# Two graph-attention layers on one core: layer 0 written out group by group, its int-to-bf16 conversions spread over 118 chunks, and the steps between the layers put in another order

## The edit

Five things are changed; the computation stays the same.

1. **Layer 0 is written out.** All 16 groups stand one after the other on VectorE, ScalarE and TensorE, without loops or registers. GpSimd and SyncE are as before.
2. **Conversions are spread.** The 456 conversions left are dealt over chunks 0 to 117 (`SPREAD_OVER` = 118), so that a chunk has 4 or 3 of them; `words_at` copies a row tile's words two chunks after its last conversion.
3. **Sign tiles.** In layer 0 VectorE makes one tile in three of four chunks (before: one of two), one in every chunk of groups 13 and 14, two in every chunk of group 15: 110 in place of 72, and ScalarE 914 in place of 952. In layer 1 VectorE makes none in the first four chunks of group 0.
4. **The check of the flag** moves in both layers: on VectorE from behind `plant` to the place where it waits for ScalarE's exponentials, on ScalarE behind these exponentials, on TensorE behind the sums for the seeds.
5. **Between the layers**: two quarters are centred ahead of the finishing of group 15 and the third within it; ScalarE squares them there; the last quarter is centred ahead of the third part of `take_wh`. The eleven steps of `plant` are dealt between the splits of Wh.

```diff
+    PREPARED = GSTEPS + 24
+    SPREAD_OVER = GROUPS * CHUNKS[0] - 10
...
-    def steps_at(c, limit):
-
-        return [s for s in range(AHEAD + c * PACE, AHEAD + (c + 1) * PACE) if s < limit]
+    def chunk_of(s):
+
+        return (s - PREPARED) * SPREAD_OVER // (TILES * STEPS - PREPARED)
+
+    def steps_at(g, c):
+
+        return [s for s in range(PREPARED, TILES * STEPS) if chunk_of(s) == g * CHUNKS[0] + c]
...
     def own_tiles(L, g, c):
 
         if L == 1:
-            return int(c % 4 != 3)
-        return int(c % 2 == 1 or (isinstance(g, int) and g >= GROUPS - 2))
+            return int(c % 4 != 3 and not (isinstance(g, int) and g == 0 and c < 4))
+        if g == GROUPS - 1:
+            return 2
+        return int(c % 4 != 0 or g >= GROUPS - 3)
...
                 nc.vector.tensor_tensor(zc[:, 3, :], zc[:, 1, :], newton[:, :], ALU.subtract).then_inc(exp_in, 1)
+                when_unsafe(dve, L, lambda: general(L))
                 dve.wait_ge(exp_ready, L + 1)
...
                             nc.vector.tensor_tensor(parts[e][:, t, 1, 0:F], rest[:, e, k, :, :], parts[e][:, t, 0, 0:F],
                                                     ALU.subtract).then_inc(parts_ready[e], 1)
-
-                if L == 0:
-                    for i in range(SPLITS // 2):
-                        split(i)
-                else:
-                    with dve.Fori(0, SPLITS // 2) as i:
-                        split(i)
-                plant(L)
+                            if i > 0 and i * 4 + k * 2 + e - 4 < 9:
+                                plant(L, i * 4 + k * 2 + e - 4)
+
+                for i in range(SPLITS // 2):
+                    split(i)
...
             prepare(0)
-            when_unsafe(dve, 0, lambda: general(0))
-            group(0, 0, ALL, True)
-            with dve.Fori(1, GROUPS - 2) as g:
-                group(0, g, ALL, False)
-            group(0, GROUPS - 2, GSTEPS, False)
-            group(0, GROUPS - 1, 0, False)
-            for step in range(8):
+            for g in range(GROUPS):
+                group(0, g, g == 0)
+            centre(1, 0)
+            centre(1, 1)
+            for step in range(5):
                 finish(0, GROUPS - 1, step)
-            normalise(1, 0)
+            centre(1, 2)
+            for step in (6, 5, 7):
+                finish(0, GROUPS - 1, step)
+            for q in range(EARLY):
+                spread_of(1, q)
+            variance(1, 0)
             invert_std(1, 0)
-            with dve.Fori(0, EARLY) as i:
+            for i in range(EARLY - 1):
                 take_wh(1, i)
-            normalise(1, 1)
+            centre(1, EARLY)
+            take_wh(1, EARLY - 1)
+            spread_of(1, EARLY)
+            variance(1, 1)
             invert_std(1, 1)
             take_wh(1, EARLY)
             prepare(1)
-            when_unsafe(dve, 1, lambda: general(1))
...
+            square_of(1, 0)
+            square_of(1, 1)
             tanh(0, GROUPS - 1)
-            normalise(1, 0)
-            rectify(1, 0, EARLY * QB)
-            normalise(1, 1)
+            square_of(1, 2)
+            root(1, 0)
+            rectify(1, 0, (EARLY - 1) * QB)
+            square_of(1, EARLY)
+            rectify(1, (EARLY - 1) * QB, EARLY * QB)
+            root(1, 1)
             rectify(1, EARLY * QB, GROUPS)
```

More of the change, by code:

```diff
@@ L111, in own_up_to @@
     def own_up_to(L, g, c):
[L113 to L120, removed]
+        if L == 0:
+            return sum(own_tiles(0, h, k) > 0 for h in range(g + 1) for k in range(c + 1 if h == g else CHUNKS[0]))
@@ L122, in chunk @@
+        here = sum(own_tiles(1, g, k) for k in range(c + 1))
+        start = own_up_to(0, GROUPS - 1, CHUNKS[0] - 1)
+        if isinstance(g, int) and g == 0:
+            return start + here
+        first, usual = [sum(own_tiles(1, h, k) for k in range(CHUNKS[1])) for h in range(2)]
+        return (g - 1) * usual + (start + first + here)
     def chunk(L, g, c):
@@ L481, in store_words, with square_of, root @@
                                ).then_inc(stored, 1)
-            def normalise(L, span):
+            def square_of(L, q):
+                act.wait_ge(centred, 4 * L + q + 1)
+                if L == 1 and q >= 2:
+                    act.wait_ge(var_sums, 4 * L + q - 1)
+                nc.scalar.activation(square[L][q], xall[L][:, q * QT:(q + 1) * QT, :], ACT.Square
+                                     ).then_inc(squared, 1)
+            def root(L, span):
                 q0, q1 = SPANS[L][span]
                 t = slice(q0 * QT, q1 * QT)
[L486 to L491, removed]
                 act.wait_ge(var_ready, L + span + 1)
@@ L707, in convert, with centre @@
                                         ALU.is_gt).then_inc(conv, 1)
-            def normalise(L, span):
-                q0, q1 = SPANS[L][span]
[L713 to L730, removed]
+            def centre(L, q):
+                t = slice(q * QT, (q + 1) * QT)
+                dve.wait_ge(x_in[q], 16 * (L + 1))
+                link(nc.vector.tensor_reduce(mean[:, t], xall[L][:, t, :], AX.X, ALU.add))
+                link(nc.vector.tensor_scalar(mean[:, t], mean[:, t], -1.0 / F, None, ALU.mult))
+                nc.vector.tensor_tensor(xall[L][:, t, :], xall[L][:, t, :],
+                                        mean[:, t].unsqueeze(2).to_broadcast((P, QT, F)),
+                                        ALU.add).then_inc(centred, 1)
@@ L731, in normalise, with spread_of, variance @@
+            def spread_of(L, q):
+                t = slice(q * QT, (q + 1) * QT)
+                dve.wait_ge(squared, 4 * L + q + 1)
+                nc.vector.tensor_reduce(var[:, t], square[L][q], AX.X, ALU.add).then_inc(var_sums, 1)
+            def variance(L, span):
+                q0, q1 = SPANS[L][span]
+                t = slice(q0 * QT, q1 * QT)
                 dve.wait_ge(var_sums, 4 * L + q1)
-                t = slice(q0 * QT, q1 * QT)
                 nc.vector.tensor_scalar(var[:, t], var[:, t], 1.0 / F, EPS, ALU.mult, ALU.add).then_inc(var_ready, 1)
-                if L == 0:
-                    for s in range(4):
-                        convert(0, s)
@@ L1030, in finish_between, with group @@
                         finish(1, g, 7)
-            def group(L, g, limit, first):
+            def group(L, g, first):
                 if L == 0:
@@ L1047, in _ @@
             constants()
-            normalise(0, 0)
+            centre(0, 0)
+            centre(0, 1)
+            spread_of(0, 0)
+            centre(0, 2)
+            spread_of(0, 1)
+            centre(0, 3)
+            spread_of(0, 2)
+            spread_of(0, 3)
+            variance(0, 0)
+            for s in range(4):
+                convert(0, s)
             invert_std(0, 0)
@@ L1154, in prepare @@
                 ins.then_inc(whmean_mm, 1)
+                when_unsafe(pe, L, lambda: general(L))
                 if L == 0:
-                    for s in range(28, GSTEPS + AHEAD):
+                    for s in range(28, PREPARED):
                         pack(0, s)
@@ L1226, in _ @@
                     prepare(1)
-                    when_unsafe(pe, 1, lambda: general(1))
                 for e in range(2):
@@ L1231, in _ @@
                 if L == 0:
[L1232 to L1235 removed]
+                    for g in range(GROUPS):
+                        group(0, g)
                 else:
                     with pe.Fori(0, LGROUPS[1] // 2) as h:
[L1238 to L1239 removed]
+                        group(1, h * 2, 0)
+                        group(1, h * 2 + 1, 1)
 _INS = ["x", "adj", "L0_gnn_W", "L0_gnn_a", "L1_gnn_W", "L1_gnn_a"]
```

116 lines of the change are left out of this document (52 added, 64 removed).

## The program it belongs to

```python
h = jnp.maximum(_layernorm(x, axis=-1), 0.0)          # x: (8192, 64)
Wh = h @ W
e = leaky_relu((Wh @ a1)[:, None] + (Wh @ a2)[None, :], 0.2)
scores = jnp.where(adj > 0, e, NEG_INF)               # adj: (8192, 8192) int32
attention = jax.nn.softmax(scores, axis=1)
x = x + elu(attention @ Wh)                           # layer 0, then the same for layer 1
```

## The kernel as it stood

| | us |
|---|---|
| median of 3 executions | 1401.1 (1397.12 to 1417.13) |
| the profiled execution | 1393.29 |
| its span, first to last instruction | 1391.6 |
| prologue, to the first mask of layer 0 | 0 to 114.3 |
| layer 0, first to last mask | 114.3 to 783.0 |
| last mask of layer 0 to first mask of layer 1 | 783.0 to 867.9 |
| layer 1 | 867.9 to 1391.6 |

### One profiled run, no edit

How to read it: one execution, slowest core, us unless ns; L and a number is a source line. 1 busy time by engine, 2 the same in 40 slices (tenths; PEclk the granted TensorE clock), 3 DMA queues, 4 the chain that set the end, 5 groups by cost and what they waited for, 6 DMA issues and landing times.

```text
span 1391.6 us, 52932 instructions
## 1 busy us (share of the span) xinstructions
PE 1154.9 (83%) x20824; PEld 1121.6 (81%) x20824; DVE 1231.1 (88%) x2210; ACT 1188.9 (85%) x1826; POOL 312.8 (22%) x520
## 2 busy tenths in 40 slices
PE   2726989888898998998898660999899989999996
PEld 2525989888888898898898540999899989999996
DVE  6787889988999898999897778989899999998996
ACT  2346999999899999999999536799899989998995
POOL 2342454444444444444420000000000000000000
PEclk9857999999999999999999875999999999999998
DMA  9998999999999999999972100000101010110000
GB/s 157 168 209 148 212 198 208 212 211 189 211 204 212 211 210 211 209 211 211 210 142 55 27 2 32 2 25 2 33 2 32 2 33 8 27 33 2 17 2 24
DMA packets 128133, 157.09 MB, mean 113 GB/s; under 512 B 59280, under 2 KB 59408, under 8 KB 128016
## 3 DMA queue, kind: packets, MB, share of 16 engines
q0 software_dynamic: 73728, 134.25, 52.3%
q1 hardware_dynamic: 54288, 21.11, 6.9%
HBM read 285.25 MB, written 4.26 MB: 208 GB/s over the span
## 4 chain that ended last, share of the span: by engine, by line
PE 33%; issue 24%; DVE 19%; ACT 15%; DMA 8%; ACTq 1%; DVEq 1%; POOL 1%; POOLq 0%; SPq 0%
PE psum L1210 30%; ACT toggle L558 11%; DMA stream<-in_adj_dram 6%; DVE work L933 5%; DVE work L969 3%; DVE toggle L964 3%; ACT stream L575 2%; DVE stream L706 2%; PE psum L1105 2%; DVE toggle L946 1%; PE psum L1191 1%; DMA x_scratch<-y_tile 1%; ACT sums L575 1%; DVE work L813 1%; POOL stream L643 0%
## 5 line engine op out<-in xcount | busy, mean ns | idle before, releaser
L1210 PE MATMUL psum<-parts_d,toggle 128*128 128x130 f16 x8192 | 983.3, 223 | 40.6 <-DVE work L969 40.4
L1210 PE MATMUL psum<-parts_g,work 128*128 128x130 f16 x8192 | 983.1, 222 | 0.0
L1210 PEld LDWEIGHTS psum<-parts_d,toggle 128*128 128x128 fp8e4 x8192 | 804.7, 98 | 45.7 <-issue 45.3
L1210 PEld LDWEIGHTS psum<-parts_g,work 128*128 128x128 fp8e4 x8192 | 811.1, 99 | 5.6 <-issue 2.3
L558 ACT ACTIVATE toggle<-s_row,steep_d 128x512 uint8 (+1 forms) x952 | 590.8, 724 | 1.2 <-issue 0.2
L558 ACT ACTIVATE toggle<-stream,steep_d 128x1024 uint8<-128x1024 f32 x416 | 440.7, 1158 | 38.4 <-PE psum L1210 37.7
L643 POOL DMA_DIRECT2D stream<-in_adj_dram x512 | 311.5, 610 | 382.7 <-DVE stream L706 320.5
L964 DVE TENSOR_TENSOR toggle<-work,toggle 128x1024 int32<-128x1024 int32 x256 | 312.3, 1220 | 62.2 <-ACT toggle L558 59.2
L969 DVE TENSOR_TENSOR work<-work,toggle 128x1024 int32<-128x1024 int32 x256 | 311.7, 1218 | 0.7
L706 DVE TENSOR_SCALAR stream<-stream 128x1024 bf16<-128x1024 bf16 x512 | 201.8, 421 | 38.2 <-DMA stream<-in_adj_dram 30.9
L1105 PE MATMUL psum<-pack_w,stream 128*128 128x8 bf16 x4096 | 132.5, 166 | 73.4 <-DVE stream L706 68.6
(11 more groups left out here) (121 smaller groups left out, 361.7 us busy)
## 6 DMA issues: line engine op xcount, KB each, us to landing
stream<-in_adj_dram POOLq DMA_DIRECT2D x512, 256.0 KB, 7.6
s_row<-s_scratch SPq DMA_DIRECT2D x16, 256.0 KB, 6.1
stream<-s_scratch SPq DMA_DIRECT2D x8, 512.0 KB, 4.3
toggle<-in_x_dram SPq DMA_DIRECT2D x4, 512.0 KB, 6.9
x_tile<-in_x_dram SPq DMA_DIRECT2D x16, 128.0 KB, 10.6
x_scratch<-y_tile SPq DMA_DIRECT2D x16, 128.0 KB, 9.5
stream<-x_scratch SPq DMA_DIRECT2D x4, 512.0 KB, 5.4
stream<-x_scratch SPq DMA_DIRECT2D x8, 256.0 KB, 4.5
```

The source lines that it names most:

```text
L1210: ins = nc.tensor.matmul(psum[:, bank, COLS[third]:COLS[third + 1]], mask.bitcast(FP8), parts[e][:, t, :, :].rearrange("p k h -> p (k h)") ...
```

## Timing with the edit

Run time went down by 1.2%.

The changed kernel takes 1380.8 us (1377.6 to 1382.5), the kernel before 1399.1 on the same chip: a ratio of 0.988, interval 0.984 to 0.993, so some 16 us faster, less than the 28 us that count as a clear difference. The ratio leaves out one slow execution of the kernel before (1417.1 us); the median of its other three is 1397.1. The prediction was 1379 us, range 1359 to 1402. The profiled execution spans 1380.8 us, 10.8 less than before.

| stretch | before, us | after, us | difference | predicted |
|---|---|---|---|---|
| up to the first mask of layer 0 | 114.3 | 106.3 | -8.0 | -9 |
| from there to the last conversion | 605.8 | 628.6 | +22.8 | +16 |
| from there to the end of layer 0's last mask | 62.9 | 41.7 | -21.2 | -21 |
| from there to the first mask of layer 1 | 84.9 | 77.9 | -7.0 | -8 |
| layer 1 | 523.7 | 526.2 | +2.5 | 0 |

The account below looks back on a forecast made before the run. The prediction took the full stream of adjacency loads to bound layer 0, with ScalarE close behind. Its terms summed as -9 - 21 + 16 - 8 = -22 us, giving 1379 us on the median's scale, range 1359 to 1402.

Parts of the forecast that it names:

- Term 1: Start of layer 0's stream: with the check moved, unpacking and loads begin earlier; gain 9 us, bounds 4 and 11.
- Term 2: Layer 0 after the last conversion: 10 chunks remain in place of 14, 42 us for 63; gain 21, bounds 17 and 23.
- Term 3: Layer 0's earlier groups: each loses 2 of ScalarE's sign tiles, which shortens nothing while the stream bounds; 0 us.
- Term 4: Layer 0's written-out code: 90 new instruction blocks beside a full stream, 0.18 us each; 16 us lost, bounds 7 and 38.
- Free fetching: Rival for layer 0: instruction blocks cost the stream nothing, so -38 us, 1363; chance 28%.
- the dear case: Rival for layer 0: each block takes a DMA engine's time, 80 us added to the stream, +42, 1443; chance 7%.
- Term 5: Between the layers: centrings, check, seeds and a sign tile moved into waits or removed; gain 8 us, bounds 4 and 10.
- Term 6: Layer 1, group 0: three tiles of 0.75 us less on VectorE; taken as 0, at best 2.
- The rival in which the checks don't get cheaper: Moved checks only stand elsewhere, the stop at 61 us breaks the stream; -12 us, 1389; chance 15%.

Follow-up runs that it names:

- half_load: The changed kernel with half the rows in each adjacency load of GpSimd's loop: 0.9652 of the kernel before, 32 us below the changed kernel.
- half_conv: The changed kernel with conversions of half the width after the first 56: 0.9855 of the kernel before, 4 us below the changed kernel.
- check_late: The changed kernel with the check back behind the preparation in both layers, on all three engines: 0.9883 of the kernel before.
- check_late_l0: The changed kernel with the check back behind the preparation in layer 0 alone, on another chip: 1379.0 us.
- loop_new: The changed kernel with the kernel before's loops and four conversions to a chunk in layer 0: 1379.5 us, 0.9879 of the kernel before.
- spread114: The changed kernel with its conversions dealt over 114 chunks, four to each, instead of 118: 1386.8 us, 0.9947 of the kernel before.
- unroll_pe: The kernel before with only TensorE's loop of layer 0 written out: 1.0069 of the kernel before, +9.6 us.
- packets: The kernel before with 98 copies of 16 KB by SyncE that nothing in layer 0 waits for: 1.0042 of the kernel before, +5.9 us.
- pe_loop116: The changed kernel with TensorE's layer 0 groups in a loop, four packings to a chunk, conversions over 116 chunks: 1384.6 us, 0.991 of the kernel before.
- after_again: The changed kernel itself, unaltered, run again on the same chip as check_late_l0: 1380.5 us.

## Review

### Why the prediction held, and which of its steps did not

**The bound.** Right that the loads set the pace (half_load -32, half_conv -4 us). Incomplete in that the stream was called full and the chunks in it free: VectorE waited more for ScalarE than for loads, and with half the bytes 118 chunks still need 596 us. Two bounds lay close together.

**Term 1, start, -9.** The events came where they were put: unpacking at 103.32, the first load at 107.08. The loads under way covered the stop at the moved check, as foreseen: at 75 us 35 conversions had started, as many as before. The stop took 6.32 us where I had 5.36 with the wait of 0.95 for the exponentials inside it. But most of the term, the check's part, is worth nothing in the end (check_late equal, check_late_l0 1.5 us faster): of 5.2 us of lead half a microsecond reaches the last conversion. That is the step that failed: an earlier start was counted at the end of the stream without asking whether the stream would keep it. Why it doesn't stays open. VectorE's waits for TensorE's packing and ScalarE's tiles in the first groups were seen, not tried. Against them as the whole cause stands loop_new, whose lead lasted in the one execution that was profiled; so written-out code or spreading may be what gives it back, and the check back in loop_new was not run.

**Term 2, tail, -21.** 41.7 us for the predicted 42, group 15 in 31.6 for 33. Its silent half was wrong: that the stream gets no longer by holding four chunks more. By spread114 it gets 7.5 us longer in the trace, and the net gain is 6.3 us by the medians.

**Term 3, ScalarE's tiles, 0.** Only seen: VectorE's waits for sign tiles fell from 24.9 to 8.8 us and those for loads rose from 14.1 to 21.5. It wasn't tried alone.

**Term 4, blocks, +16.** That blocks cost time beside a full stream is right, the size was off: 0.12 us a block instead of 0.18, so +10 for the 83 new ones by unroll_pe, within the bounds. The 0.18 was the excess of one window of 24.7 us, laid on its four large blocks alone although two small ones stand there too. Free fetching falls (0.08 is the interval's lower end, and that is the price of the bytes alone), and so does the dear case, which began at 0.42. Where the price arises stays open: loads are slower, and TensorE itself stands on "issue" for 12 to 21 us, with a full stream only. My prediction had the first way alone. No run parted the two, since packets went in pieces and pe_loop116 made new waits. Of the rule in the Trainium skill (Runtime: NRT & Kernel Launch, section on instruction fetch mechanics) that crossing a block is mostly hidden, half_load agrees as far as its matmuls' waits go, and unroll_pe disagrees by 9.6 us.

**Term 5, between the layers, -8.** -7.0. The first two centrings took 3.7 us of the 6.05, the waits of 0.87 and 1.12 are gone, and the new wait for Wh cost 2.70 (2.2 foreseen). The check gained nothing against the kernel before (4.42 for 3.47 and 0.95), and against check_late, where 1.25 and 0.95 stand, it lost 2.2. The seeds and the sign tile weren't tried alone; with the 1.0 and 0.7 put down for them the parts come to 4.7, and 2.3 of the 7.0 are not accounted for.

**Term 6, layer 1, 0.** +2.5 here; see the last section.

The stretch's +22.8 is thus about 10 for blocks, 7.5 for four more chunks and 5 that fit the start's lead that is given back. This sum is an estimate and does not close: check_late and check_late_l0, without the lead, have 619.5 and 618.9 us, only 13 to 14 above the kernel before, and after_again, the same kernel as the changed one, has 623.6. In this pair of profiled executions the sum of -22 missed by 11: +1 at the start, +6.8 in the stretch, +1 between the layers, +2.5 in layer 1. By the ratio (0.0117 x 1399 = 16) it missed by 6. The rival in which the checks don't get cheaper was right in its outcome, since term 1 and the check's part of term 5 gain next to nothing, and wrong in its mechanism, since the stop at the exponentials did not break the stream; the time stayed near the forecast since blocks were cheaper than I took them. That the median came within 2 us of 1379 is in part luck: errors of term 1 and term 2 one way and of term 4 the other, and a base that was 2 us lower in the four executions than in the three.

No version that does the whole work beats the changed kernel beyond the uncertainty: 0.9873, 0.9879, 0.9881 and 0.9883 are the same.

### What to carry to other kernels

Halve the load and halve the work, each alone, before calling a stage bound by one of them: the first shows the next bound, and if that is within a few per cent, work that is moved into the stage is not free. A gain at the start of a long stage counts only if the stage keeps it to its end, so compare counts at several times and not the first event alone. Where transfers fill the queues, code in a loop that fetches nothing can be worth as much as the finer schedule that written-out code allows.

### What was not expected of the hardware

With layer 0 of TensorE written out, its matmuls waited on "issue" for 11.8 to 21.2 us between 200 and 690 us in all eight profiles with full loads, and for none in half_load (74 blocks at 116 GB/s) and in the five profiles with the loop. The weight loads waited on "issue" in looped code too (35 us in the kernel before), so only the matmuls' waits are a sign of the blocks.

The stop of a check has no fixed price: behind the preparation of layer 0 it took 5.30 to 6.53 us, behind that of layer 1 from 1.25 (check_late) to 3.47, and where it had moved to the exponentials 6.03 to 6.49 and 4.31 to 4.56. What sets it was not tried. 6.32 and 4.42 look like 5.36 and 3.47 with the 0.95 of the exponentials added, but check_late's 6.45 and 1.25 do not bear that out.

Layer 1, whose code differs in its first four chunks at most, takes 524.8 to 526.2 us in the nine profiles with TensorE's layer 0 written out and 521.9 to 523.8 in the five with it looped. Why was not tried.
